# Normalisation and low parts of the images prepared in the loop, on GpSimd instead of VectorE

**Trace summary.** One profiled execution on the slowest core, in us unless ns is written; L12 is line 12 of the kernel. 1 busy time (PEld: TensorE's weight loads), 2 busy tenths in 40 slices (PEclk: granted clock), 3 DMA queues, 4 the chain that ended last, 5 costly groups with the idle time before them and its releaser, 6 DMA issues.

```text
span 4105.7 us, 86323 instructions
## 1 busy us (share of the span) xinstructions
PE 3722.1 (91%) x34785; PEld 3073.6 (75%) x34785; DVE 2998.4 (73%) x6101; ACT 2412.3 (59%) x5061; POOL 11.9 (0%) x21
## 2 busy tenths in 40 slices
PE   4899979998899988999979999799997999889996
PEld 2688858887588876888758886688866888679974
DVE  7877758777587766877677776787757777576756
ACT  4665556665566546665565665666646656465545
POOL 1000000000000000000000000000000000000000
PEclk9999989999899999999999999999999999899998
DMA  3333205332053320533115331243302433023311
GB/s 131 123 111 103 77 1 167 113 110 75 6 173 109 111 67 24 176 112 106 48 44 168 108 106 39 83 138 116 101 27 99 140 107 98 20 91 94 95 37 42
DMA packets 314305, 379.37 MB, mean 92 GB/s; under 512 B 20142, under 2 KB 251054, under 8 KB 313614
## 3 DMA queue, kind: packets, MB, share of 16 engines
q1 hardware_dynamic: 313898, 373.76, 28.3%
HBM read 304.81 MB, written 68.88 MB: 91 GB/s over the span
## 4 chain that ended last, share of the span: by engine, by line
PE 70%; DVE 19%; ACT 6%; issue 4%; DMA 0%; DVEq 0%; SPq 0%; POOL 0%; ACTq 0%; POOLq 0%
PE bank L1513 30%; PE bank L1560 15%; PE bank L1663 9%; PE bank L1426 5%; PE bank L1484 3%; DVE work L811 2%; PE bank L1492 2%; DVE work L788 2%; PE bank L1651 2%; ACT work L1199 1%; PE bank L1409 1%; DVE x L847 1%; DVE work L694 1%; DVE work L796 1%; ACT work L1159 1%
## 5 line engine op out<-in xcount | busy, mean ns | idle before, releaser
L1513 PE MATMUL bank<-work,wt 128*128 128x256 f16 x13824 | 1724.0, 272 | 2.3 <-DVE work L811 2.3
L1513 PEld LDWEIGHTS bank<-work,wt 128*128 128x128 f16 x13824 | 1327.6, 97 | 132.5 <-DVE work L811 4.5
L811 DVE TENSOR_TENSOR work<-bank,work 128x360 f16<-128x360 f32 (+1 forms) x1536 | 848.2, 552 | 302.8 <-ACT work L1180 295.8
L1180 ACT ACTIVATE work<-bank 128x360 f16<-128x360 f32 (+1 forms) x1536 | 747.2, 487 | 462.0 <-PE bank L1560 438.4
L1560 PE MATMUL bank<-work 128*128 128x180 f16 (+1 forms) x9216 | 1005.0, 246 | 1.8 <-issue 0.8
L1560 PEld LDWEIGHTS bank<-work 128*128 128x128 f16 x9216 | 774.3, 97 | 64.6 <-issue 33.8
L1166 ACT ACTIVATE work<-work 128x512 f16<-128x512 f32 (+1 forms) x640 | 375.4, 587 | 397.6 <-DVE work L788 396.8
L788 DVE SCALAR_TENSOR_TENSOR work<-work,bank 128x512 f32<-128x512 f32 (+1 forms) x640 | 401.5, 627 | 239.6 <-ACT work L1159 229.6
L1159 ACT ACTIVATE work<-bank,small 128x512 f32<-128x512 f32 (+1 forms) x640 | 411.1, 642 | 277.5 <-PE bank L1484 273.5
L796 DVE SCALAR_TENSOR_TENSOR work<-work 128x512 f16<-128x512 f32 (+1 forms) x640 | 405.5, 634 | 50.6 <-ACT work L1166 45.2
L1663 PE MATMUL bank<-wqkvt,work 128*128 128x384 f32 x1024 | 371.2, 518 | 0.0
(11 more groups left out here) (160 smaller groups left out, 3423.7 us busy)
## 6 DMA issues: line engine op xcount, KB each, us to landing
work<-xt_scratch SPq DMA_DIRECT2D x1536, 128.0 KB
x<-in_x_dram SPq DMA_DIRECT2D x64, 512.0 KB, 5.4
xt_scratch<-work SPq DMA_DIRECT2D x128, 256.0 KB, 4.0
out_dram<-x SPq DMA_DIRECT2D x64, 512.0 KB, 3.0
work<-in_x_dram SPq DMA_DIRECT2D x56, 512.0 KB, 4.7
work<-in_x_dram SPq DMA_DIRECT2D x42, 640.0 KB, 4.4
work<-in_x_dram SPq DMA_DIRECT2D x14, 576.0 KB, 4.8
work<-in_L_conv_w_conv_dram SPq DMA_DIRECT2D x1, 2304.0 KB, 13.9
```

The costliest lines, as they stand in the source:

```text
L811: nc.vector.tensor_tensor(lo, src, hi, ALU.subtract).then_inc(s("s_lo"), 1)
L1180: nc.scalar.activation(hi, src, ACT.Copy).then_inc(s("s_hi"), 1)
L1513: ins = mm(bank[BANK_O[oh]][:, 0:MP].rearrange("p (u n) -> p u n", u=MB), wt[:, k * NH + half, a, oh * P:(oh + 1) * P], S[par][b][:, half, ...
```

**Starting point.**

- median of 3 runs: 4103.31 us (4101.28 to 4112.4)
- profiled execution, own time / span: 4107.46 us / 4105.7 us
- TensorE matmuls busy: 3722.1 us (91%)
- TensorE weight loads busy: 3073.6 us (75%)
- VectorE busy: 2998.4 us (73%), 6101 instructions
- ScalarE busy: 2412.3 us (59%)
- GpSimd busy: 11.9 us (0%), 21 instructions
- chain that ended last: PE 70%, DVE 19%, ACT 6%, issue 4%
- mean granted TensorE clock: 0.965

**Reference program.**

```python
# layer 0: group norm, then a deformable 3x3 convolution, added to x
x = x + _L0_conv_ref(_gn(x), w_off, b_off, w_conv)
#   out = conv3x3(xn, w_off) + b_off         27 channels: dy, dx and mask of 9 taps
#   sampled = bilinear samples of xn at (y + dy, x + dx), zero outside
#   y = sampled * sigmoid(mask);  einsum('bkhw,ok->bohw', y, w_conv)
# layer 1: group norm, then linear attention with RMS norms, added to x
x = x + _L1_conv_ref(_gn(x), g1, mem_kv, w_qkv, w_out, b_out, g2)

def _gn(v, G=32, eps=1e-5):
    g = v.reshape(B_, G, C_ // G, H_, W_)
    m = jnp.mean(g, axis=(2, 3, 4), keepdims=True)
    s = jnp.var(g, axis=(2, 3, 4), keepdims=True)
    return ((g - m) / jnp.sqrt(s + eps)).reshape(v.shape)
```

**Patch.** For the images prepared in the loop, GpSimd normalises and makes the low parts, with the same operands; VectorE does so only in plan ALONE. GpSimd's program now holds this work for images 1 to 7, between the steps that it had, with waits for the scale (all of VectorE's steps for it), the loaded rows and ScalarE's high parts. It isn't tied to the step of the other engines.

```diff
+        def normalize(n, c, h):
+            pool.wait_ge(s("dve_gn0"), (n + 1) * GN_STEPS)
+            pool.wait_ge(s(f"xs_in{c % 2}"), ((n - 1) * NC + (NC + c) // 2 + 1) * 16)
+            v = xs[c % 2][:, h, inside(c)]
+            nc.gpsimd.tensor_scalar(v, v, gst[0][:, 9, h:h + 1], gst[0][:, 10, h:h + 1], ALU.mult,
+                                    ALU.add).then_inc(s("xn_ready"), 1)
+
+        def low_part(n, c, h):
+            pool.wait_ge(s("xn_hi"), (n * NC + c) * NH + h + 1)
+            hi, lo = (xp[c % 2][:, part, h, inside(c)] for part in range(2))
+            if h == 0 and c in (0, NC - 1):
+                edge = slice(0, W) if c == 0 else slice(XW - W, XW)
+                nc.gpsimd.memset(xp[c % 2][:, :, :, edge], 0.0)
+            nc.gpsimd.tensor_tensor(lo, xs[c % 2][:, h, inside(c)], hi, ALU.subtract).then_inc(s("xn_lo"), 1)
+
+        def front(n, g, plan):
+            for c, k in chunk_steps(plan, g):
+                if k in (0, 1):
+                    normalize(n, c, k)
+                if k in (3, 4):
+                    low_part(n, c, k - 3)
...
         for i in range(ni):
-            if i == ni - 1:
+            if i < ni - 1:
+                for g in range(NM * NJ):
+                    front(i + 1, g, INLINE)
+            else:
                 far_over_all()
             ones_of_v(i)
...
             for c, k in chunk_steps(plan, g):
-                if k in (0, 1):
+                if k in (0, 1) and plan is ALONE:
                     normalize(n, c, k)
-                if k in (3, 4):
+                if k in (3, 4) and plan is ALONE:
                     low_part(n, c, k - 3)
```

More of the change, by code:

```diff
@@ L284, in deform_attention @@
     NWT = KK * NH * 4 // 8
+    GN_STEPS = 2 + 2 + 1 + 2 + 4 + 2
     N_CONST, N_LATE = 6, 8 + 4 + 1 + 2 + 1
@@ L502, in _, with inside @@
             nc.gpsimd.partition_all_reduce(wall[:, n, 0:1], wmax[:, n, 0:1], P, amax).then_inc(s("wall_ready"), 1)
+        def inside(c):
+            return slice(W if c == 0 else 0, XW - W if c == NC - 1 else XW)
+        def normalize(n, c, h):
[17 more added lines that the diff above has]
+                    low_part(n, c, k - 3)
         def far_over_all():
@@ L567, in gn_scale @@
         d.wait()
-    GN_STEPS = 2 + 2 + 1 + 2 + 4 + 2
     @block.vector
```

**Predicted.** TensorE sets the pace, busy 3722.1 of 4105.7 us; about 60% of at most 5.7 us an image of its waits on VectorE, 24 us over seven images, is saved, giving 4082 us, range 4058 to 4112 us.

**Outcome.** New time over old: 0.9915, so faster.

The changed kernel takes 4068.05 us (median of 4, 4066.62 to 4072.2) beside 4102.3 us for the kernel before in the same sittings: a ratio of 0.9915, 95% interval 0.9895 to 0.9936. That is 34 us less.

A forecast was written before the change was run, and what follows sets the result against it.

The forecast's parts named there:

- 24 us gained in the loop: Macro loop, seven images: about 60% of at most 5.7 us an image of TensorE's waits on VectorE would be saved.
- the 160 us taken off VectorE: 112 normalisations and 112 low parts, medians 605 and 824 ns, leave VectorE: 23 us an image, nearly all off the path.
- the transposes' wait for low parts: Transposes of L1409 in the loop: TensorE waits 2.2 us on VectorE's low parts, a wait that can reach the end.
- a part of the coefficient matmuls' wait: Before L1492 in the loop: part of TensorE's 3.5 us wait goes because VectorE's backlog gets shorter.
- that contention: GpSimd's SBUF accesses slow simultaneous VectorE instructions; one of two ways to about 4180 us; slower by over 0.3%: chance 0.13.
- Its estimates of GpSimd: GpSimd, 640 elements: 0.6 to 1.1 us with one input, 1.1 to 1.8 with two, from a memset's 0.86 ns an element.
- Its 45 us an image: GpSimd's added work in the loop: 32 instructions make about 45 us in an image of nearly 500 us.
- Its order: GpSimd ordered by data alone: rows load about twelve steps ahead; four 2 us steps let a 1.8 us low part arrive in time.

**Why the prediction was right in size, and where its reasons were wrong.**

The main cause: each time a chunk (512 pixels of the next image) is prepared, VectorE is busy almost without a gap for about 14 us, and TensorE, which sets the pace, waits for it; the change takes work out of that burst. With the normalisation alone on GpSimd the kernel took 4067.3 us (ratio 0.9918), as little as with the whole change (4068.05 us, 0.9915), and the loops of its first seven images were 40.6 us shorter than before, where the change's were 30.6 us shorter. So the low parts, moved on top of it, cost 10 us in the loops, because on GpSimd they slow VectorE: held until VectorE's fp32 scaling was done, they brought the change to 4058.4 us, ratio 0.9881. The two medians are alike only because the attention stages of the changed kernel's profiled execution, which neither edit touches, were 11.6 us shorter, at a higher granted clock.

- The prediction said 4082 us, in a range of 4058 to 4112 us, with 24 us gained in the loop. The measured 4068.05 us lies in that range, and the direction was right. (The 24 us were taken off the profiled span of 4105.7 us; from the median of 4103.3 us the same sum gives 4079 us.) The term was sized too small: the loops of the profiled executions became 30.6 us shorter, 4.4 us an image where 3.4 were counted, and the medians differ by 34 us.
- It said that nearly all of the 160 us taken off VectorE lies off the path, since VectorE is the faster engine. In sum that holds: 157.2 us left VectorE and 30.6 us came out of the loops. As a reason it failed. VectorE is busy 73% of the span, but 12.37 of 13.7 us in the steps at the start of a chunk, where TensorE waits for its coefficients and its low parts. With VectorE's work put back for no use beside GpSimd's, the kernel took 4145 us although the low parts still came 5.6 us early: it is the load in those steps that costs. (GpSimd also slows VectorE in that kernel, so its size says less than its direction.)
- It counted the transposes' wait for low parts at 2.2 us an image, from one stretch of one image. That was right: in the first seven loops these waits were 15.2 us, 2.2 an image, and the change took all of them. It had no term for what went with them: 4.3 us of waits of the transposes on ScalarE's copies, and TensorE's time in the transposes that no earlier matmul covers, which fell from 60.9 to 52.0 us with the same number of matmuls and nearly the same mean length. That TensorE restarts more slowly behind a wait would explain it and was only argued. Low parts ended 0.1 us after TensorE came to them in the median chunk before the change, and 4.9 us ahead after it.
- That wait was in part only the place where the burst showed. With the transposes merely one step later and everything on VectorE, the wait was gone as well, but the convolution waited 14.8 us for VectorE where it had waited 2.3, and the kernel gained 11 us and not 34. In the loops it gained 3.3 us an image where the change gained 4.4 (2.3 and 4.2 in the steps that prepare chunks), so when TensorE meets the burst counts as well as what VectorE has to do in it.
- It counted on a part of the coefficient matmuls' wait. That hardly came: their idle time over the whole kernel went from 30.6 to 27.0 us. With the normalisation alone on GpSimd it went to 17.3 us, with both moved and the low parts held to 18.6. What kept it up in the change was GpSimd beside VectorE.
- It named that contention only as the way to a loss, with 4180 us. It came, and it ate a part of the gain instead. Of 64 scalings of the offsets in fp32 on VectorE, the 42 that began while a GpSimd low part ran took a median of 1493 ns; the 7 that began just ahead of one and the 15 that met none took 424 ns. In sum the scalings gave back 43.6 us and the coefficients' low parts 31.6 us of the 157.2 us. Holding GpSimd's low parts moved the ratio of the change from 0.9915 to 0.9881.
- Its estimates of GpSimd held: 0.6 to 1.1 us for one input (median 0.877), 1.1 to 1.8 us for two (1.400). Its 45 us an image are the sum of the upper bounds; 39 were measured. Its order held too: the normalisation ended 28 us (median) ahead of ScalarE's use, and ScalarE's idle time in front of the high parts fell from 6.5 us to none in the first seven loops.
- It didn't foresee the attention. In the profiled executions 11.3 of the 39.3 us between the spans come from there, where the change does nothing, at another granted clock (0.90 instead of 0.86 in the first image). Whether the change caused that was not settled. Executions of the same mean granted clock set it aside: at 0.966, 0.967 and 0.968 the kernel before, run beside the first experiments, took 4100.6, 4097.4 and 4094.6 us in the mean, the changed kernel 4069.4, 4067.9 and 4068.2. That is 26 to 31 us, about what the loops gave. With the normalisation alone it is 40 us (4065.3 and 4067.6 beside 4105.5 and 4107.1 us, at 0.963 and 0.964), again what its loops gave.

The page GPSIMD Engine Reference of the Trainium skill says in its section Specifications that GpSimd shares its SBUF interfaces with VectorE and that VectorE's instructions contend if they run in a 2-port mode or have two inputs in SBUF. The traces agree as far as they show it. The coefficients' low parts, with two inputs in SBUF, took 1265 ns in the median behind a GpSimd instruction and 691 ns alone; the low parts of the samples, with one input in PSUM, took 525 ns either way. The fp32 scaling from SBUF to SBUF, with one input, took 1493 and 424 ns; in which mode it ran no trace shows.

The same page, section Engine selection, puts GpSimd at about half of VectorE's speed for elementwise work with two inputs and calls one input "roughly line-rate". Here the two-input low part took 1400 ns on GpSimd and 824 ns on VectorE, 1.7 times as long; the one-input normalisation took 877 and 605 ns, 1.45 times. The normalisations that met none of VectorE's scalings and coefficient low parts took 874 ns for 640 elements and 818 ns for 576, so an estimate from these two is 0.9 ns an element and some 300 ns that don't depend on the size.

**What to carry to other kernels.**

An engine that is busy for 73% of the span can be full for 14 us in every 33 and hold up the one that sets the pace: cut the span into the steps of the schedule and look at each engine's busy time there, before calling work off the path. When work goes to GpSimd, look at which VectorE instructions it will run beside: here those with two SBUF inputs and the fp32 scaling from SBUF to SBUF lasted past the end of a GpSimd instruction that had begun first, and those fed from PSUM kept their time. If GpSimd's result has slack, let it wait for the VectorE instruction that it would hurt: that wait moved the ratio from 0.9915 to 0.9881 with both works moved, and from 0.9983 to 0.9909 with the low parts alone. And when small gains are compared, compare the stage that was changed: the attention, untouched, took between 685.8 and 701.1 us in these kernels.

**What the hardware showed that was not expected.**

VectorE's short fp32 scaling did not slow by a share but waited for its neighbour: it began at 1250.36 us beside a GpSimd low part from 1250.17 to 1251.57 us, and ended at 1251.85 us, 1.49 us for work of 0.424 us. The order of the two starts decided which one waited. Seven times in the kernel after, the scaling began first, by 5 to 16 ns; it then took 424 ns each time, and GpSimd's low part of 576 elements took 1560 to 1562 ns instead of the 1277 to 1288 that the others of that size took. One of the seven:

```profile
950.97 0.42 DVE L740 TENSOR_SCALAR work<-work 41x512 f32<-41x512 f32 x1
950.97 1.56 POOL L524 TENSOR_TENSOR work<-work 128x576 f16<-128x576 f32 x1
```

The attention took between 85 and 88 us an image with the same work: in the first seven images 85 us where its mean granted clock was 0.90, 87 to 88 us where it was 0.845 to 0.865. Of these seven stages, two were of the short kind before, five after the change, and none with the normalisation alone on GpSimd. In the first image of the kernel before, TensorE idles 2.7 and 5.9 us at the start of the attention for the statistics and the first sums, and the granted clock is at 1.2 GHz. It was still partly there when TensorE had become fully busy; in the kernel after, it was back at 2.4 GHz by then (windows of the kernel before, and then of the kernel after):

```profile
518.24:528.80 10.56, 4.63 (x15) 3.33 (x15) 6.35 (x20) 6.00 (x9) 0.00 (x0) 0.50 0.00 1
528.80:546.00 17.20, 17.20 (x61) 11.30 (x60) 6.42 (x14) 9.29 (x24) 0.00 (x0) 0.81 0.00 0
```

```profile
516.42:527.80 11.38, 5.46 (x22) 4.16 (x22) 6.33 (x20) 6.61 (x11) 0.00 (x0) 0.55 0.00 1
527.80:538.00 10.20, 10.20 (x39) 6.49 (x39) 4.19 (x10) 5.92 (x17) 0.00 (x0) 1.00 0.00 0
```

So a shorter loop doesn't have to show in the time. With the normalisation alone on GpSimd the loops were 10 us shorter than with the whole change and the attention 11.6 us longer, and the two kernels took the same time, 4067.3 and 4068.05 us. Why the clock came back earlier in one than in the other stays open.
